# A recommendation tower: second layer turned round, one more table selected by one-hot matmuls, and shorter rings

### What is the reference?

```python
e = jnp.stack([tbl_0[ids[:, 0]], ..., tbl_25[ids[:, 25]]], axis=1)     # 2048 x 26 x 128
sd = jnp.einsum('bfd,bd->bf', e, dense)
ss = jnp.einsum('bfd,bgd->bfg', e, e)
pairs = ss[:, iu, ju]                                                  # upper triangle
z = jnp.concatenate([dense, sd, pairs], axis=1)
h = jnp.concatenate([z, dense], axis=1)
h = jnp.maximum(h @ W_top1 + b_top1, 0.0)                              # 607 -> 512
h = jnp.maximum(h @ W_top2 + b_top2, 0.0)                              # 512 -> 256
y = h @ W_top3                                                         # 256 -> 1
```

### What was edited?

Four things change. The second layer uses the samples' first-layer output as weights and W2 as moving operand, so that its output has samples on partitions; the third layer becomes three VectorE passes over 256 columns. Table 2 is selected and not gathered in the last unit, which then has 11 selected tables where it had 9. Tables are loaded where their low half stays, and split there; four of them are split during stage 1. The ring of gathered rows has 19 places for 29, the ring of one-hot parts 4 for 6.

```diff
-CHOICE = [25, 24, 23, 22, 20, 18, 13, 12, 7, 6]
-PER_UNIT = [9, 10, 10, 10, 10, 10, 10, 9]
+CHOICE = [25, 24, 23, 22, 20, 18, 13, 12, 7, 6, 2]
+PER_UNIT = [9, 10, 10, 10, 10, 10, 10, 11]
-GRAM_ROOMS = 3
+SPLIT_LATE = {6: (0, 1), 8: (2, 3), 9: (4, 5), 10: (6, 7)}
-ROWS_RING = 29
+ROWS_RING = 19
-PARTS_RING = 6
+PARTS_RING = 4
-PIECES = L1 + L2 + 1
+PIECES = L1 + 1
 for _T in range(TILES - 3):
-    for _p in range(PIECES - 1):
-        PIECE_AT.setdefault((_T + 2, _p + 1), []).append((_T, _p))
-    PIECE_AT.setdefault((_T + 3, 0), []).append((_T, PIECES - 1))
+    for _p, _m in enumerate([1, 2, 3, 4, 6]):
+        PIECE_AT.setdefault((_T + 2, _m), []).append((_T, _p))
...
+        with nc.sbuf_tensor("table_raw", [P, NS, CELLS, P], F32) as table_raw:
+            pass
         table_lo = sb("table_lo", [P, NS, CELLS, P], F32R)
...
-        raws = [rooms[SPLIT_ORDER.index(k)] for k in range(NS)]
+        raws = [table_raw[:, k, :, :].rearrange("p c d -> p (c d)") for k in range(NS)]
...
@@ VectorE, layer @@
-                elif p < L1 + L2:
-                    nc.vector.tensor_scalar(h2T[:, p - L1, first:first + P], bank[:, 0:P], b2[:, p - L1:p - L1 + 1],
-                                            0.0, ALU.add, ALU.max).then_inc(layer_out, 1)
                 else:
-                    nc.vector.tensor_copy(y_all[:, job:job + 1], bank[:, 0:1]).then_inc(layer_out, 1)
+                    if job > 0:
+                        dve.wait_ge(y_ready, job)
+                    nc.vector.tensor_tensor(h2[:, :], bank[:, 0:N2], b2_row[:, :], ALU.add)\
+                      .then_inc(biased, 1)
+                    dve.wait_ge(biased, job + 1)
+                    nc.vector.scalar_tensor_tensor(h2[:, :], h2[:, :], 0.0, w3_row[:, :], ALU.max, ALU.mult)\
+                      .then_inc(weighed, 1)
+                    dve.wait_ge(weighed, job + 1)
+                    nc.vector.tensor_reduce(y_all[:, job:job + 1], h2[:, :], mybir.AxisListType.X, ALU.add)\
+                      .then_inc(y_ready, 1)
...
+                    if s == 1:
+                        for k, (_, lower) in SPLIT_LATE.items():
+                            if lower == m:
+                                lower_part(k)
...
@@ TensorE, layer @@
-                elif p < L1 + L2:
-                    for c in range(L1):
-                        pe.wait_ge(layer_out, PIECES * job + c + 1)
-                        last = nc.tensor.matmul(bank[:, 0:P], w2[:, c, (p - L1) * P:(p - L1 + 1) * P],
-                                                h1T[:, c, first:first + P], start=(c == 0), stop=(c == L1 - 1))
-                else:
-                    for c in range(L2):
-                        pe.wait_ge(layer_out, PIECES * job + L1 + c + 1)
-                        last = nc.tensor.matmul(bank[:, 0:1], h2T[:, c, first:first + P], w3[:, c:c + 1],
-                                                start=(c == 0), stop=(c == L2 - 1))
+                else:
+                    for c in range(L1):
+                        pe.wait_ge(layer_out, L1 * job + c + 1)
+                        last = nc.tensor.matmul(bank[:, 0:N2], h1T[:, c, first:first + P], w2[:, c, :],
+                                                start=(c == 0), stop=(c == L1 - 1))
```

More of the change, by code:

```diff
@@ L199, in dlrm_tower @@
         w2 = sb("w2", [P, L1, N2])
-        w3 = sb("w3", [P, L2])
+        w3_row = sb("w3_row", [P, N2])
         b1 = sb("b1", [P, L1])
-        b2 = sb("b2", [P, L2])
+        b2_row = sb("b2_row", [P, N2])
         h1T = sb("h1T", [P, L1, UNIT])
-        h2T = sb("h2T", [P, L2, UNIT])
+        h2 = sb("h2", [P, N2])
         y_all = sb("y_all", [P, TILES])
[L210 to L213, removed]
-        raws = [rooms[SPLIT_ORDER.index(k)] for k in range(NS)]
+        raws = [table_raw[:, k, :, :].rearrange("p c d -> p (c d)") for k in range(NS)]
         w1x = h1T[:, :, :].rearrange("p c s -> p (c s)").rearrange("p (h n) -> p h n", h=2)
@@ L247, in dlrm_tower @@
         layer_out = sem("layer_out")
+        biased = sem("biased")
+        weighed = sem("weighed")
+        y_ready = sem("y_ready")
         out_done = sem("out_done")
@@ L253, in bank_of @@
             if job == TILES - 1:
-                return [chosen_ps[0], chosen_ps[1], product[1], product[2], product[3], layer_ps, product[0]][p]
+                return [chosen_ps[0], chosen_ps[1], product[1], product[2], product[3]][p]
             if job == TILES - 3 and p % 2:
@@ L310, in bring_back @@
                 u = T // 2
-                if T == 0:
-                    sp.wait_ge(table_lo_ready, NS)
                 if T >= 4:
@@ L345, in _ @@
             sp.dma_start(w2[:, :, :], W_top2.rearrange("(c p) n -> p c n", p=P)).then_inc(w_in, 16)
-            sp.dma_start(w3[:, :], W_top3.rearrange("(c p) o -> p (c o)", p=P),
-                         allow_slow_non_contiguous=True).then_inc(w_in, 16)
+            sp.dma_start(w3_row[:, :], W_top3.rearrange("n o -> o n").partition_broadcast(P)).then_inc(w_in, 16)
             sp.dma_start(b1[:, :], b_top1.rearrange("(c p) -> p c", p=P),
                          allow_slow_non_contiguous=True).then_inc(w_in, 16)
-            sp.dma_start(b2[:, :], b_top2.rearrange("(c p) -> p c", p=P),
-                         allow_slow_non_contiguous=True).then_inc(w_in, 16)
+            sp.dma_start(b2_row[:, :], b_top2.rearrange("(o n) -> o n", o=1).partition_broadcast(P))\
+              .then_inc(w_in, 16)
             load_x(2)
@@ L371, in _ @@
                     load_spread(u, k)
-            sp.wait_ge(layer_out, PIECES * TILES)
+            sp.wait_ge(y_ready, TILES)
             sp.dma_start(out_v, y_all[:, :]).then_inc(out_done, 16)
@@ L421, in lower_part @@
                 dve.wait_ge(table_hi_ready, SPLIT_ORDER.index(k) + 1)
+                if k not in SPLIT_FIRST and k < PER_UNIT[0]:
+                    dve.wait_ge(parts_used, TABLE_PARTS * (k + 1))
                 nc.vector.tensor_tensor(table_lo[:, k, :, :].rearrange("p c d -> p (c d)"),
@@ L457, in _ @@
                     make_part(0, TABLE_PARTS * k + h)
-            for n, k in enumerate(SPLIT_ORDER[len(SPLIT_FIRST):]):
+            for n, k in enumerate(SPLIT_ORDER[len(SPLIT_FIRST):NS - len(SPLIT_LATE)]):
                 lower_part(k)
@@ L508, in copy_chosen @@
                     free(2 * u + 1)
-                    if u == 1:
-                        act.wait_ge(table_lo_ready, PER_UNIT[0])
                 act.wait_ge(parts_used, TABLE_PARTS * (i + 1))
@@ L525, in copy_products @@
                 at = T * BATCHES + m
-                if T == 0 and m == 0:
-                    act.wait_ge(table_lo_ready, GRAM_ROOMS)
                 if m < 2 and T >= 2:
@@ L560, in _ @@
                     copy_dense(0)
-                for n in {0: [3], 2: [5], 4: [7], 6: [0], 7: [2], 8: [4, 6, 8, 9]}.get(k, []):
+                for n in {0: [3], 2: [5], 4: [7], 6: [0], 7: [2], 8: [4]}.get(k, []):
                     upper_part(n)
@@ L570, in _ @@
                         copy_lot(s, n)
+                    if s == 1:
+                        for k, (upper, _) in SPLIT_LATE.items():
+                            if upper == m:
+                                upper_part(k)
                     u, w = window_of(s, m)
@@ L649, in pairs_part, with last_dense @@
                                         start=False, stop=(c == CHUNKS - 1))
[L651 to L656, removed]
+            def last_dense():
+                for who in range(2):
+                    pe.wait_ge(products_out[who], copied(who, TILES - 1, BATCHES - 1))
+                for p in range(L1):
                     dense_part(TILES - 1, p)
@@ L665, in layer @@
                     pe.wait_ge(products_out[who], copied(who, TILES - 1, 0))
-                if 0 < j < PIECES * (TILES - 1):
-                    pe.wait_ge(layer_out, j - 1 if job >= TILES - 3 and p > 0 else j)
+                if job < TILES - 1:
+                    back = 2 if job >= TILES - 3 and p > 0 else 1
+                    if p >= back:
+                        pe.wait_ge(layer_out, L1 * job + p - back + 1)
+                    elif job > 0:
+                        pe.wait_ge(biased, job)
                 if p < L1:
@@ L709, in _ @@
                     for job, p in PIECE_AT.get((s, m), []):
-                        if s == TILES and p == PIECES - 1:
-                            last_dense(job)
+                        if (job, p) == (TILES - 2, L1):
+                            last_dense()
                         layer(job, p)
```

### Where does the old version spend its time?

The page is one execution under the profiler, slowest core; times in us unless marked ns, Lnnn a source line. Parts: engine busy times, 40 slices in busy tenths (PEclk is TensorE's granted clock), DMA queues, the critical chain, the costliest instruction groups (busy, mean ns, idle before and its releaser), DMA issues.

```text
span 354.5 us, 10701 instructions
## 1 busy us (share of the span) xinstructions
PE 342.9 (97%) x4404; PEld 334.2 (94%) x4404; DVE 242.2 (68%) x754; ACT 154.1 (43%) x223; POOL 248.4 (70%) x267
## 2 busy tenths in 40 slices
PE   6899989999999999999999999999999999999996
PEld 5699878999999999999999999999999999999896
DVE  4799998766857578467858658585794677673232
ACT  1256755445253543436253442535435362435400
POOL 6777777777777777777777777777777777777100
PEclk9999999999999999999999999999999999999999
DMA  5886966548545664356635454365643556442330
GB/s 190 302 280 228 255 152 128 135 97 135 105 104 120 126 126 114 88 119 123 130 108 112 115 125 105 100 126 122 134 106 88 115 116 124 104 110 57 65 70 7
DMA packets 76604, 44.88 MB, mean 127 GB/s; under 512 B 53245, under 2 KB 70509, under 8 KB 76556
## 3 DMA queue, kind: packets, MB, share of 16 engines
q1 hardware_dynamic: 66590, 26.86, 33.8%
q0 software_dynamic: 8320, 17.06, 19.5%
q10 hardware_dynamic: 1646, 0.29, 0.5%
HBM read 38.41 MB, written 5.76 MB: 125 GB/s over the span
## 4 chain that ended last, share of the span: by engine, by line
PE 81%; DVE 8%; DMA 5%; issue 2%; POOL 2%; SPq 1%; ACT 0%
PE chosen_ps L603 19%; PE chosen_ps L605 18%; PE product L633 13%; PE layer_ps L647 10%; PE turned L616 7%; PE layer_ps L681 7%; DVE onehot L416 5%; PE layer_ps L641 3%; DMA gram<-in_tbl 3%; DVE table_lo L422 2%; POOL rows L395 2%; PE layer_ps L686 1%; DMA pairs<-gram_dram 1%; DMA rows<-in_tbl,ids 1%; PE product L647 1%
## 5 line engine op out<-in xcount | busy, mean ns | idle before, releaser
L395 POOL DMA_INDIRECT rows<-in_tbl,ids x260 | 247.6, 952 | 80.2 <-issue 75.0
L416 DVE TENSOR_SCALAR onehot<-ids_spread,row_of 128x256 fp32r<-128x256 int32 x624 | 196.4, 382 | 5.7 <-DMA ids_spread<-in_ids_rows 4.2
L603 PE MATMUL chosen_ps<-onehot,table_hi 128*128 128x256 f32 x584 | 153.4, 298 | 0.4 <-DVE onehot L416 0.3
L605 PE MATMUL chosen_ps<-onehot,table_lo 128*128 128x256 f32 x584 | 144.1, 282 | 0.0
L603 PEld LDWEIGHTS chosen_ps<-onehot,table_hi 128*128 128x128 f32 x584 | 110.7, 190 | 1.9 <-DVE onehot L416 0.9
L605 PEld LDWEIGHTS chosen_ps<-onehot,table_lo 128*128 128x128 f32 x584 | 111.2, 190 | 0.0
L512 ACT COPY eT<-chosen_ps 128x256 f32<-128x256 f32 x78 | 49.9, 640 | 86.5 <-PE chosen_ps L605 77.7
L500 ACT COPY eT<-turned 128x512 f32<-128x512 f32 (+1 forms) x66 | 44.7, 677 | 58.6 <-PE turned L616 57.3
L531 ACT COPY gram<-product 118x416 f32<-118x416 f32 x58 | 48.4, 929 | 21.3 <-PE product L633 17.8
L633 PEld LDWEIGHTS product<-eT 128*54 128x54 f32 x2048 | 52.8, 130 | 3.5 <-issue 1.5
L633 PE MATMUL product<-eT 128*54 128x52 f32 x2048 | 55.0, 214 | 1.1 <-issue 1.1
(11 more groups left out here) (46 smaller groups left out, 126.6 us busy)
## 6 DMA issues: line engine op xcount, KB each, us to landing
ids_spread<-in_ids_rows SPq DMA_DIRECT2D x78, 128.0 KB
gram_dram<-gram SPq DMA_DIRECT2D x62, 87.8 KB
rows<-in_tbl,ids POOLq DMA_INDIRECT x260, 3.3
eT<-in_tbl SPq DMA_DIRECT2D x6, 512.0 KB, 7.1
pairs<-gram_dram SPq DMA_DIRECT2D x31, 58.5 KB
gram<-in_tbl SPq DMA_DIRECT2D x3, 512.0 KB, 7.6
xT<-in_xT SPq DMA_DIRECT2D x8, 128.0 KB
w1p<-in_W_top SPq DMA_DIRECT2D x1, 702.0 KB
```

The lines of the kernel that those rows point to most:

```text
L395: nc.gpsimd.indirect_dma_start(out=rows[:, at % ROWS_RING, :], out_offset=None, in_=tables[TABLE_OF[f]], in_offset=bass.IndirectOffsetOnAx ...
L416: made = nc.vector.tensor_scalar(onehot[:, at % PARTS_RING, j, :], ids_spread[:, i % IDS_RING, :], row_of[:, c:c + 1], None, ALU.is_equal)
L603: nc.tensor.matmul(chosen_ps[i % 2][:, 0:UNIT], table_hi[:, k, c, :], hot, start=(c == 0), stop=False)
L605: last = nc.tensor.matmul(chosen_ps[i % 2][:, 0:UNIT], table_lo[:, k, c, :], hot, start=False, stop=(c == CELLS - 1))
```

### How fast was the old version?

| | before |
|---|---|
| time, median of three runs (least to most) | 356.21 us (354.39 to 357.32) |
| profiled execution: time / span | 356.31 us / 354.5 us |
| TensorE busy, share of span | 342.9 us, 97% |
| VectorE / ScalarE / GpSimd busy | 242.2 / 154.1 / 248.4 us |
| granted TensorE clock | 1.00 throughout |
| share of the last chain: PE / DVE / DMA / POOL | 81% / 8% / 5% / 2% |
| f32 matmul of 128 columns (second layer), mean of a record | 275 ns, 232 records |
| f32 matmul of 256 columns (selection in unit 0), mean of a record | 401 ns, 80 records |
| TensorE waiting for one-hot parts, whole run | 1.5 us and 0.3 us |

### Faster or slower?

New time over old: 1.1165, so slower.

The kernel after takes 397.24 us (median of four runs, 396.25 to 398.73) against 356.0 us before (354.39 to 357.32): a ratio of 1.1165 (95% interval 1.1139 to 1.119), 11.7% slower. The span of the profiled execution goes from 354.5 to 394.4 us at a granted clock of 1.00 in both.

A forecast was written before the change was run, and what follows sets the result against it. The prediction took TensorE to bound the kernel, at about 20.6 us per tile. 356 us before, plus 24 us of stalls, less 3.5 us net of TensorE work, gave 376 us, range 360 to 384.

The forecast's parts named there:

- Which engine bounds it: Most of the span: TensorE never rests at about 20.6 us a tile; GpSimd's gathers take about 20.0 us per tile.
- What leaves and what comes to TensorE: Lighter layers save about 7 us over some 14 tiles; last unit's selections add 3.8 less 0.4; net about -3.5 us.
- The wait: Slots in stages 2 to 14: TensorE stalls until VectorE evicts and makes parts; 3.1 us per odd stage, 1.3 even.
- The size: Stalls over stages 2 to 14 sum to 27 us, 24 counted; whole kernel 376 us, range 360 to 384.
- Each pause: Per slot: up to 0.3 us after transposes, about 0.6 without, about 1.4 in slot 7 of odd stages.
- some pieces should come early: Layer pieces in stages 2 to 14: some come early, so 24 us of the 27 us of stalls are counted.
- The other side: VectorE makes up its lag in slots without a piece and under the products, TensorE stays fed: 351 us; faster 0.15.

### Why the prediction had the right cause and half the size

**The main cause.** The ring of one-hot parts with four places for six, together with VectorE's order of work, makes the kernel 41 us slower: VectorE makes no part for a slot before it has evicted the layer piece of the slot before, and four places don't last TensorE until then. With that one number changed in the kernel before, it took 399.33 us for 356.81; with the number put back in the kernel after, 352.48 us; with four places kept and VectorE's evictions moved behind the parts of the next slot, 354.42 us.

**Which engine bounds it: right.** The forecast had TensorE never resting over most of the span; in stages 2 to 14 of the kernel before its listed rests are 0.29 us and 0.66 us, and none of them is for parts. Each pause in its selection lengthens the stage. GpSimd, at 20.0 us a tile, had only 0.6 us of slack to the 20.6 us of a stage, but was not what held the kernel after: with 29 places for gathered rows it still took 397.17 us. With six places for parts in the kernel after, a stage takes 20.08 us, so that GpSimd's slack is down to an estimated 0.1 us (16 gathers of 1.25 us): what is taken off TensorE next may meet the gathers, which no run here tests.

**What leaves and what comes to TensorE: right.** Forecast were 0.5 us saved per stage, about 3.4 us added by the two tables newly selected in the last unit (6 and 2), 3.5 us net. With six places for parts in the kernel after, the two stages 6 and 7 take 40.16 us for 41.18, which is 0.51 us each; stages 13 and 14 take 2.65 us more than before; and the kernel is 4.3 us faster. That run leaves out the eleventh table's load and split.

**The wait: right in kind.** The forecast was that TensorE enters a slot with too few parts, that the next ones come only after VectorE's eviction, and that slot 7 of odd stages (the last eighth of such a stage) loses most because three passes of 1.3 us stand ahead. The trace shows just this: in stage 9 the passes take 1.25 us (242.01 to 243.26) and TensorE rests 1.34 us there. The Trainium skill says in Perfetto Trace Analysis, Optimization Strategy, that the same gap coming back on the engine that should be saturated can mean too little SBUF or PSUM for the next tile, by the count of buffers or the size of tiles. The trace agrees, with 38 such waits of 25.5 us in all. The order counts as much: with four places and the evictions moved behind the next slot's parts, stages 4 to 12 take 180.25 us, the same as with six places in the old order.

**The size: the step that failed.** 27 us of stalls were summed over stages 2 to 14 (six odd stages at 3.1 us and seven even ones at 1.3 are 27.7), and 24 counted; 376 us was the result, range 360 to 384, and 397.24 was measured. Beside the kernel after with six places for parts, stages 2 to 14 lost 43.7 us (306.17 for 262.45). Three terms were mis-sized.

- Each pause was priced short. A slot without transposes was to lose about 0.6 us; slot 3 of stage 9 lost 0.84 us (2.12 for 1.28) and slot 5 0.80 us. TensorE enters slot 3 at 230.37, while VectorE sees the piece only at 230.65: the 0.27 + 0.60 us to the next part begin 0.28 us after the slot, where the forecast reads as if they began with it. Slots 2 and 4, which begin with transposes, lost 0.36 and 0.27 us for up to 0.3, and slot 7 1.57 us for 1.4. And each new start of TensorE costs about 0.1 us more, which the forecast left out. So an odd stage lost 3.9 us and not 3.1, an even one 2.1 and not 1.3 (stages 4 to 12): with stages 2 and 3, 10 us in all.
- The last unit was priced as any other. It has 88 cells, so a slot uses 2.93 of the four parts and not 2.67. Stages 13 and 14 lost 6.5 and 3.8 us beside the kernel after with six places: 10.3 us for 4.4, 6 us more.
- 3 us were taken off because some pieces should come early. None did: of the 56 first-layer pieces that pass through the layers' own PSUM tile, VectorE waited for TensorE at 55, 61.0 us in all, and 1.0 us at the remaining one. In the kernel before it waited for TensorE at 48.

These sum to 19 us of the 21 that were missed; what the other 2 are is open.

**The other side**, in which VectorE makes up its lag in the slots without a piece and the time is 351 us, did not come about with four places. It has no work that it may do ahead there, because the ring is full; its idle time for places is 23.0 us. Close to that time is what the kernel takes with six (352.48 us).

### What carries over to other kernels?

As this kernel shows it, a ring between two engines has to cover the longest stretch in which the producer is bound to something else, counted in what the consumer uses meanwhile, and an eviction that waits for the consumer itself is such a stretch. Before shortening a ring to make room, look at what stands ahead of the producer's next piece in its own program: moving a wait behind it can be worth as much as the places (354.42 us with four places, 352.48 with six). Busy shares don't warn of this: VectorE was 68% busy before and 64% after, and 41 us were lost.

### What did the runs show of the hardware?

A short pause of TensorE costs more than the pause. Between the high and low matmul of one cell there are 0.12 us in a running stream, but 0.19 to 0.23 us after a listed wait (231.58 to 231.81) and 0.21 us after one too short to be listed as a wait (232.16 to 232.37). It is 0.20 us as well at the first cell of a slot, where the operation changes and no wait is listed (230.37 to 230.57).

Listed waits count less than the pauses cost. In stages 2 to 14 the waits of TensorE's matmuls for parts add up to 23.1 us, and these stages lost 43.7 us. The distances between starts of neighbouring selection matmuls tell where: those from a low matmul to the next high one are 35.1 us longer in all than with six places, and those from a high one to its low one 8.3 us. The first sum is larger than the listed waits because a record lasts 0.28 us where starts lie 0.12 us apart, so that a pause is listed only from the end of the record on, and the shortest are not listed at all (228.12 to 228.46). The pauses, up to 1.93 us, did not lower the granted clock, which is 1.00 over the profile of the kernel after.
